# Moving four expert-weight splits from VectorE to GpSimd in the second quarter of a mixture-of-experts attention

## The chip, the cores and the metric

The kernel runs on the 8 cores of one Trainium2 chip. Each core computes a slice of the output of its own, with no exchange between them. The metric is the device time of the slowest core in microseconds (us). TensorE does the matmuls, VectorE, ScalarE and GpSimd the elementwise work, and SyncE (SP) issues the loads.

## The reference

Three blocks with residual connections on x (64 x 32 x 256): cross attention to a context of 257 keys, linear attention over random features, and a feed-forward block that begins with a mixture-of-experts attention. The change lies in that last attention. Cut to what matters:

```
gv = gate(x, Wsel_v)                      # per head 8 experts, sigmoid, the two best kept
v  = einsum('bsd,bhse,hedp->bhsp', x, gv, Wv)
att = softmax(q @ k.T / sqrt(64))         # q, k = rope(x Wq), rope(x Wk)
o  = att @ v
go = gate(x, Wsel_o)
out = einsum('bhsp,bhse,hepd->bsd', o, go, Wo)
```

There are 16 heads, 8 experts, 64 columns per head. Wv of a head is a 256 x 512 matrix (all experts side by side), Wo of a head a 512 x 256 matrix.

## The kernel before

The matmuls of this stage need more precision than one pass in the fast 32-bit format (fp32r) gives. So each operand is taken apart: ScalarE copies it to a rounded part ("hi"), and VectorE or GpSimd subtracts that from the raw value to get the rest ("lo"). A product is then three matmuls: hi x hi, hi x lo, lo x hi. The subtraction is called a split. For a weight matrix of one head it is one instruction of 128 x 1024 elements: `split_wv` (L1435) for the value weights, `split_wo` (L1440) for the output weights, and `split_wqk` for the query and key weights of a quarter.

The 16 heads are done in four quarters q of 4 heads h. A core has two tiles t of 128 tokens (OWN = 2). A step u = 2q + t does the 4 heads of a quarter for a tile, so there are 8 steps, and heads are counted n = 4u + h, from 0 to 31. The weights of a quarter serve two steps and their buffers are overwritten for the next quarter: value weights are rounded and split for quarter q+1 during the last tile of quarter q, output weights during the first tile of their own quarter.

Nothing is scheduled by a planner. Each engine has its own written program of the same loop over steps and heads, and waits on semaphores:

- TensorE, per head n: the value projection of head n (`project_v`), the sum of the attention times v for head n-1 (`sum_v`), the transpose of the gated result of head n-2 (`turn_o`, L1910), and the output projection of head n-3 (`project_out`). In an odd step's first two heads it also projects queries and keys for the next pair of steps, in its fourth head it computes the scores of the next step, and in the first head it turns the attention weights (`turn_att`, L1883).
- VectorE, per head: gates and sums v (L1758, L1762), and splits the transposed o of head n-2 (L1766). In the first quarter it also works out the gates for quarters 1 to 3 in pieces (`later_gates`, L1693 to L1720). In the fourth head it does the front of the next step's softmax (L1741, L1743), in the first head its back (L1748 to L1752). In odd steps it multiplies the projected queries and keys by the rotary tables (L1734), the second part only after GpSimd has rotated the first.
- GpSimd: gates o of head n-1 (`gate_o`, L1545), adds the rotary products (`rotate`, L1539), does the splits of even heads, and the query/key split.
- ScalarE: exponentials, roundings, and copies from PSUM.
- SP: loads, in a fixed order. A load into a raw weight buffer waits for the split that read it last.

The splits are counted in one semaphore for even heads and one for odd heads, and both TensorE and SP wait for these counts. TensorE waits for the value split of a head before that head's projection in the first tile of a quarter, and for the output split before the head's first output projection.

Of the kernel before, what the change touches and what calls it, by code (L numbers as in the profile page):

```python
# [22 lines left out]
OWN = TILES // CORES  # L23
# [1330 lines left out]
def mixture_attention(nc, io, g):  # L1354
# [5 lines left out]
    with ExitStack() as ctx:  # L1360
# [74 lines left out]
        def split_wv(engine, ops, q, h):  # L1435
            engine.wait_ge(wv_rounded, QHEADS * q + h + 1)
            ops.tensor_tensor(wv_lo[:, h], wv_raw[:, h], wv_hi[:, h].bitcast(F32), ALU.subtract).then_inc(wv_split[h % 2], 1)
# [95 lines left out]
        def _(pool):  # L1533
# [16 lines left out]
            def step(q, t, slot, first, last, final):  # L1550
                u = OWN * q + t
                par = slot % 2
                for h in range(QHEADS):
                    if h == 2 and par == 1 and not final:
                        rotate(u + 1, 1)
                    if h == 0 and not first:
                        gate_o(u - 1, QHEADS - 1)
                    if h > 0:
                        gate_o(u, h - 1)
                    if h == 1 and par == 1 and not final:  # L1560
                        rotate(u + 1, 0)
                    if first and h > 0:
                        split_wo(pool, nc.gpsimd, 0, h)
                    if q == 0 and t == 1 and h == 0:
                        for raw in (g.ff_b1_raw, g.ff_b2_raw):
                            ins = nc.gpsimd.memset(raw, 0.0)
                        ins.then_inc(g.ff_zeroed, 1)
                    if t == OWN - 1 and not final and h == 0:
                        split_wv(pool, nc.gpsimd, q + 1, 0)
                    if t == 0 and not first and h == 0:  # L1570
                        split_wv(pool, nc.gpsimd, q, 2)
                    if t == 0 and not first and h % 2 == 1:
                        split_wo(pool, nc.gpsimd, q, h - 1)
                    if t == OWN - 2 and h == 2 and not final:
                        split_wqk(pool, q + 1)

# [91 lines left out]
        def _(dve):  # L1668
# [103 lines left out]
            def step(q, t, slot, first, last, final):  # L1772
                u = OWN * q + t
                par = slot % 2
                for h in range(QHEADS):
                    n = QHEADS * u + h
                    if par == 1 and h in (1, 2) and not final:
                        rope_products(u + 1, h - 1)
                    if h == 0:
                        softmax_back(u)  # L1780
                    gate_v(u, h)
                    if not (first and h < 2):
                        split_o(n - 2, h)
                    if q == 0:
                        later_gates(n)
                    if t == 0 and not first and h % 2 == 1:
                        split_wo(dve, nc.vector, q, h)
                    if h == 3 and not last:
                        softmax_front(u + 1)
                    if last and h > 0:  # L1790
                        split_ff_bias(dve, h - 1)
                    if h == 3 and not first:
                        update_src(u - 1, (u - 1) % OWN, 1 - par)
                    if t == OWN - 1 and not final and h % 2 == 1:
                        split_wv(dve, nc.vector, q + 1, h)

            def later_gates(n):
# [565 lines left out]
```

## Time and profile before

| | |
|---|---|
| median of 3 runs | 677.05 us (675.19 to 677.67) |
| the profiled execution | 674.98 us, span of its slowest core 673.1 us |
| busy share of the span | TensorE 92%, VectorE 69%, ScalarE 60%, GpSimd 54% |
| mean granted TensorE clock, slowest core | 0.989 |
| load of a quarter's query/key weights, issue to landing | 5.3 us (median) |
| value-weight split | GpSimd 2.41 us, VectorE 1.22 us (medians) |

The expert attention takes the span from about 505 to 651 us, and each step some 15 to 20 us of it. The quarter that the change speaks of (steps 2 and 3) begins near 548 us and ends near 579 us. In the rows, "[1.49 <-DVE mo_att L1752]" says that the engine was idle for 1.49 us before the row and that VectorE's line 1752 ended the wait. PE is TensorE, DVE VectorE, ACT ScalarE, POOL GpSimd, SP SyncE.

### The profile page before, as it was taken

How to read it: one execution, taken by the hardware profiler on the slowest of the kernel's cores; microseconds unless marked ns; L12 is line 12 of the kernel's file. 1: busy time of each engine (PE TensorE's matmuls, PEld its weight loads, DVE VectorE, ACT ScalarE, POOL GpSimd, SP SyncE). 2: the span in 40 equal slices, each digit the busy share in tenths (PEclk: the TensorE clock that was granted, in tenths of full speed). 3: DMA queues.
4: the chain of work that ended last, by engine and by line, in shares of the span. 5: the costliest groups of instructions: out<-in, count | busy, mean ns of one | idle time of the engine just before them, and what ended most of it. 6: DMA issues, size and time to landing. Idle time of an engine off the chain costs nothing. (4 is left out here: it accounts for less than half of the span.)

```text
span 673.1 us, 23761 instructions; the slowest of 8 cores (668.5 to 673.1 us)
## 1 busy us (share of the span) xinstructions
PE 621.8 (92%) x9729; PEld 558.6 (83%) x9729; DVE 464.1 (69%) x1010; ACT 404.3 (60%) x902; POOL 362.6 (54%) x565
## 2 busy tenths in 40 slices
PE   3979999999999999999999999989787899999996
PEld 2878998989988989989899898977685778888776
DVE  2556766765766656567666675658769998888866
ACT  2667777677676676676767767654552343635451
POOL 5564663663655626447566474525208568686442
PEclk9989999999999999999999999999799899999999
DMA  6252132322322322221121212000047325242000
GB/s 180 47 128 69 45 96 63 82 71 80 85 58 77 94 55 59 50 67 45 51 61 52 61 42 59 13 12 2 2 147 262 109 80 191 90 161 94 2 1 17
DMA packets 42539, 49.85 MB, mean 74 GB/s; under 512 B 24184, under 2 KB 27964, under 8 KB 42432
## 3 DMA queue, kind: packets, MB, share of 16 engines
q1 hardware_dynamic: 42432, 48.33, 24.9%
q8 instruction: 79, 1.29, 0.8%
q14 instruction: 28, 0.23, 0.1%
HBM read 45.94 MB, written 0.33 MB: 69 GB/s over the span
## 5 line engine op out<-in xcount | busy, mean ns | idle before, releaser
L402 POOL TENSOR_TENSOR xa_ctx_lo<-xa_ctx_ring,xa_ctx_hi 128x516 fp32r<-128x516 f32 x64 | 82.4, 1288 | 97.6 <-ACT xa_ctx_hi L539 97.6
L565 ACT ACTIVATE xa_probs<-xa_score,xa_neg_max 128x257 f32<-128x257 f32 x256 | 103.2, 485 | 31.7 <-DVE xa_neg_max L736 31.7
L731 DVE SCALAR_TENSOR_TENSOR xa_kT_lo<-xa_kbank,xa_bk,xa_kT_hi 128x258 fp32r<-128x258 f32 x128 | 61.7, 483 | 52.2 <-ACT xa_kT_hi L552 48.6
L740 DVE COPY xa_probsT<-xa_ptrans 128x512 f32<-128x512 f32 x63 | 43.6, 692 | 73.0 <-PE xa_ptrans L1080 72.6
L1046 PE MATMUL xa_kbank<-xa_ctx_hi,xa_wk_hi 128*128 128x258 f32 x256 | 79.7, 311 | 8.0 <-issue 5.1
L552 ACT ACTIVATE xa_kT_hi<-xa_kbank,xa_bk 128x258 fp32r<-128x258 f32 x128 | 61.6, 484 | 40.7 <-PE xa_kbank L1046 40.1
L736 DVE TENSOR_REDUCE xa_neg_max<-xa_score 128x2 f32<-128x514 f32 x128 | 82.1, 683 | 0.2 <-PE xa_score L1072 0.2
L1080 PE MATMUL xa_ptrans<-ident,xa_probs 128*128 128x128 f32 x508 | 76.2, 272 | 2.3 <-ACT xa_probsT L569 1.6
L1059 PE MATMUL xa_vbank<-xa_wv_hi,xa_ctx_hi 128*128 128x256 f32 x256 | 77.2, 301 | 0.0
L1046 PE MATMUL xa_kbank<-xa_ctx_hi,xa_wk_lo 128*128 128x258 f32 x256 | 73.2, 286 | 0.0
L1046 PE MATMUL xa_kbank<-xa_ctx_lo,xa_wk_hi 128*128 128x258 f32 x256 | 73.0, 285 | 0.0
L1059 PE MATMUL xa_vbank<-xa_wv_hi,xa_ctx_lo 128*128 128x256 f32 x256 | 71.8, 281 | 0.0
L1059 PE MATMUL xa_vbank<-xa_wv_lo,xa_ctx_hi 128*128 128x256 f32 x256 | 71.7, 280 | 0.0
L558 ACT ACTIVATE xa_v<-xa_vbank 128x512 f32<-128x512 f32 x64 | 38.3, 598 | 43.2 <-PE xa_vbank L1059 43.2
L1080 PEld LDWEIGHTS xa_ptrans<-ident,xa_probs 128*128 128x128 f32 x508 | 58.6, 140 | 2.7 <-ACT xa_probsT L569 1.8
L1046 PEld LDWEIGHTS xa_kbank<-xa_ctx_hi,xa_wk_hi 128*128 128x128 f32 x256 | 49.2, 192 | 11.6 <-issue 10.1
L1545 POOL TENSOR_TENSOR mo_gated_o<-mo_o,mo_gate 128x512 f32<-128x512 f32 x32 | 36.6, 1144 | 33.0 <-ACT mo_o L1612 33.0
L1093 PEld LDWEIGHTS xa_vbank<-xa_v,xa_probsT 128*32 128x32 f32 x4096 | 41.3, 110 | 12.0 <-issue 7.9
L427 POOL TENSOR_TENSOR xa_last_part<-xa_v_last_rows,xa_probs 128x68 f32<-128x68 f32 x64 | 20.1, 314 | 57.3 <-issue 47.0
L1093 PE MATMUL xa_vbank<-xa_v,xa_probsT 128*32 128x17 f32 x4096 | 47.4, 186 | 2.4 <-issue 2.2
L1046 PEld LDWEIGHTS xa_kbank<-xa_ctx_lo,xa_wk_hi 128*128 128x128 f32 x256 | 49.6, 194 | 0.0
L1046 PEld LDWEIGHTS xa_kbank<-xa_ctx_hi,xa_wk_lo 128*128 128x128 f32 x256 | 49.3, 192 | 0.0
(373 smaller groups left out, 1811.8 us busy)
## 6 DMA issues: line engine op xcount, KB each, us to landing
xa_ctx_ring<-in_ctxT SPq DMA_DIRECT2D x64, 258.0 KB, 3.0
mo_wv_raw<-in_mo_wv SPq DMA_DIRECT2D x16, 512.0 KB, 4.3
mo_wo_raw<-in_mo_wo SPq DMA_DIRECT2D x16, 512.0 KB, 4.4
xa_o_rows<-xa_o_part SPq DMA_DIRECT2D x248, 8.0 KB, 1.7
xa_v_last_rows<-v_last_dram SPq DMA_DIRECT2D x64, 34.0 KB
mo_wqk_raw<-in_mo_wqk SPq DMA_DIRECT2D x4, 512.0 KB, 5.3
mo_wv_raw<-in_ff_w SPq DMA_DIRECT2D x4, 512.0 KB, 4.0
x<-in_x SPq DMA_DIRECT2D x14, 128.0 KB, 2.6
```

Source lines behind the costliest of these rows:

```text
L402: nc.gpsimd.tensor_tensor(ctx_lo[:, n % CTX_PARTS], ctx_ring[:, n % BPT], ctx_hi[:, n % CTX_PARTS].bitcast(F32), ALU.subtract).then_inc(ct ...
L552: nc.scalar.activation(kT_hi[:, n % 2, c], kbank[c][:, 0:KEY_COLS], ACT.Identity, bias=bk[:, c:c + 1]).then_inc(k_rounded[c], 1)
L558: nc.scalar.activation(v[:, n % 2, :, :, 0:HEAD_DIM], vbank[:, :].rearrange("p (c h d) -> p c h d", c=CH, h=HEADS), ACT.Copy).then_inc(v_c ...
L565: nc.scalar.activation(probs[:, n % 2, gr], score[:, gr, 0:KEYS], ACT.Exp, bias=neg_max[:, gr:gr + 1]).then_inc(probs_ready, 1)
L731: nc.vector.scalar_tensor_tensor(kT_lo[:, n % 2, c], kbank[c][:, 0:KEY_COLS], bk[:, c:c + 1], kT_hi[:, n % 2, c].bitcast(F32), ALU.add, AL ...
L736: nc.vector.tensor_reduce(neg_max[:, 2 * c:2 * c + 2], score[:, 2 * c:2 * c + 2, 0:KEYS], AX_X, ALU.max, negate=True).then_inc(max_ready, 1)
L740: nc.vector.tensor_copy(probsT[:, 1], ptrans[:, :]).then_inc(pT_copied[1], 1)
L1046: ins = nc.tensor.matmul(kbank[c][:, 0:KEY_COLS], w[:, d, feats], part[:, n % CTX_PARTS, d], start=(k == 0), stop=(k == 5))
L1059: ins = nc.tensor.matmul(vbank[:, c * DIM:(c + 1) * DIM], part[:, n % CTX_PARTS, d, keys], w[:, d], start=(k == 0), stop=(k == 5))
L1080: ins = nc.tensor.transpose(area[:, (2 * kc + gr) * P:(2 * kc + gr + 1) * P], probs[:, n % 2, 2 * c + gr, kc * P:(kc + 1) * P], g.ident[:, :])
L1093: ins = nc.tensor.matmul(heads_out[rows, gr], probsT[:, gr // 2, 2 * kc + gr % 2, rows], v[:, n % 2, kc, GROUP_HEADS * gr + j], start=(kc ...
L1545: nc.gpsimd.tensor_tensor(gated_o[:, h % 2].rearrange("p (e d) -> p e d", e=EXPERTS), o[:, h].unsqueeze(1).to_broadcast([P, EXPERTS, MOE_D ...
```

## The change

All weight splits of quarter 1 are done by GpSimd. Before, VectorE did those of the odd heads. Value splits of heads 1 and 3 stand now in the last head of step 1 and the second head of step 2, output splits of heads 1 and 3 in the third head of step 2 and the first head of step 3. Quarters 2 and 3 are as before.

```diff
@@ GpSimd, in step(), for h in range(QHEADS)
                     if t == 0 and not first and h == 0:
                         split_wv(pool, nc.gpsimd, q, 2)
+                    if t == OWN - 1 and q == 0 and h == 3:
+                        split_wv(pool, nc.gpsimd, 1, 1)
+                    if t == 0 and q == 1 and h == 1:
+                        split_wv(pool, nc.gpsimd, 1, 3)
                     if t == 0 and not first and h % 2 == 1:
                         split_wo(pool, nc.gpsimd, q, h - 1)
+                    if t == 0 and q == 1 and h == 2:
+                        split_wo(pool, nc.gpsimd, 1, 1)
+                    if t == 1 and q == 1 and h == 0:
+                        split_wo(pool, nc.gpsimd, 1, 3)
                     if t == OWN - 2 and h == 2 and not final:
                         split_wqk(pool, q + 1)
@@ VectorE, in step(), for h in range(QHEADS)
-                    if t == 0 and not first and h % 2 == 1:
+                    if t == 0 and q > 1 and h % 2 == 1:
                         split_wo(dve, nc.vector, q, h)
@@
-                    if t == OWN - 1 and not final and h % 2 == 1:
+                    if t == OWN - 1 and q > 0 and not final and h % 2 == 1:
                         split_wv(dve, nc.vector, q + 1, h)
```

On GpSimd, from the gatings of the end of step 1 to the query/key split of step 2, this stood in the program before:

```order
L1545 TENSOR_TENSOR mo_gated_o<-mo_o,mo_gate 128x512 x3
L1437 TENSOR_TENSOR mo_wv_lo<-mo_wv_raw,mo_wv_hi 128x1024
L1545 TENSOR_TENSOR mo_gated_o<-mo_o,mo_gate 128x512
L1442 TENSOR_TENSOR mo_wo_lo<-mo_wo_raw,mo_wo_hi 128x1024
L1545 TENSOR_TENSOR mo_gated_o<-mo_o,mo_gate 128x512
L1453 TENSOR_TENSOR mo_wqk_lo<-mo_wqk_raw,mo_wqk_hi 128x1024
```

In the changed program the same place on GpSimd reads:

```order
L1545 TENSOR_TENSOR mo_gated_o<-mo_o,mo_gate 128x512 x2
L1437 TENSOR_TENSOR mo_wv_lo<-mo_wv_raw,mo_wv_hi 128x1024
L1545 TENSOR_TENSOR mo_gated_o<-mo_o,mo_gate 128x512
L1437 TENSOR_TENSOR mo_wv_lo<-mo_wv_raw,mo_wv_hi 128x1024
L1545 TENSOR_TENSOR mo_gated_o<-mo_o,mo_gate 128x512
L1437 TENSOR_TENSOR mo_wv_lo<-mo_wv_raw,mo_wv_hi 128x1024
L1442 TENSOR_TENSOR mo_wo_lo<-mo_wo_raw,mo_wo_hi 128x1024
L1545 TENSOR_TENSOR mo_gated_o<-mo_o,mo_gate 128x512
L1442 TENSOR_TENSOR mo_wo_lo<-mo_wo_raw,mo_wo_hi 128x1024
L1453 TENSOR_TENSOR mo_wqk_lo<-mo_wqk_raw,mo_wqk_hi 128x1024
```

The three gatings at the start are of heads 5, 6 and 7, and a value split (mo_wv_lo) now stands between those of 6 and 7. Another stands behind head 8's, and an output split (mo_wo_lo) behind head 9's, ahead of the query/key split.

Further on GpSimd, from the query/key split of step 2 to the rotation of step 3 (mo_qk), this stood before:

```order
L1453 TENSOR_TENSOR mo_wqk_lo<-mo_wqk_raw,mo_wqk_hi 128x1024
L1545 TENSOR_TENSOR mo_gated_o<-mo_o,mo_gate 128x512
L1442 TENSOR_TENSOR mo_wo_lo<-mo_wo_raw,mo_wo_hi 128x1024
L1545 TENSOR_TENSOR mo_gated_o<-mo_o,mo_gate 128x512
L1437 TENSOR_TENSOR mo_wv_lo<-mo_wv_raw,mo_wv_hi 128x1024
L1545 TENSOR_TENSOR mo_gated_o<-mo_o,mo_gate 128x512
L1539 TENSOR_TENSOR mo_qk<-mo_same,mo_cross 128x2x128 x4
```

And now, at the same place on GpSimd:

```order
L1453 TENSOR_TENSOR mo_wqk_lo<-mo_wqk_raw,mo_wqk_hi 128x1024
L1545 TENSOR_TENSOR mo_gated_o<-mo_o,mo_gate 128x512
L1442 TENSOR_TENSOR mo_wo_lo<-mo_wo_raw,mo_wo_hi 128x1024
L1545 TENSOR_TENSOR mo_gated_o<-mo_o,mo_gate 128x512
L1437 TENSOR_TENSOR mo_wv_lo<-mo_wv_raw,mo_wv_hi 128x1024
L1442 TENSOR_TENSOR mo_wo_lo<-mo_wo_raw,mo_wo_hi 128x1024
L1545 TENSOR_TENSOR mo_gated_o<-mo_o,mo_gate 128x512
L1539 TENSOR_TENSOR mo_qk<-mo_same,mo_cross 128x2x128 x4
```

One more output split stands ahead of head 12's gating and of the rotation.

On VectorE, at the turn from step 1 to step 2, from the last gate instruction to the attention product of step 2, this stood before:

```order
L1720 TENSOR_TENSOR mo_gate<-mo_equal,mo_sigmoid 128x384
L1741 TENSOR_REDUCE mo_row_max<-mo_sbank 128x4
L1743 TENSOR_TENSOR mo_shifted<-mo_sbank,mo_row_max 128x128
L1770 TENSOR_TENSOR src<-mo_outbank,src 128x256
L1437 TENSOR_TENSOR mo_wv_lo<-mo_wv_raw,mo_wv_hi 128x1024
L1748 TENSOR_REDUCE mo_row_sum<-mo_exped 128x4
L1750 RECIPROCAL mo_inv_sum<-mo_row_sum 128x4
L1752 TENSOR_TENSOR mo_att<-mo_exped,mo_inv_sum 128x128
```

And now, on VectorE (its lines moved by 8 in the changed file):

```order
L1728 TENSOR_TENSOR mo_gate<-mo_equal,mo_sigmoid 128x384
L1749 TENSOR_REDUCE mo_row_max<-mo_sbank 128x4
L1751 TENSOR_TENSOR mo_shifted<-mo_sbank,mo_row_max 128x128
L1778 TENSOR_TENSOR src<-mo_outbank,src 128x256
L1756 TENSOR_REDUCE mo_row_sum<-mo_exped 128x4
L1758 RECIPROCAL mo_inv_sum<-mo_row_sum 128x4
L1760 TENSOR_TENSOR mo_att<-mo_exped,mo_inv_sum 128x128
```

The value split of head 3 (mo_wv_lo) is gone from between the update of src and the row sums. The other three splits leave VectorE's program in the same manner.

## Rows read from the trace of the kernel before

**Rows 1.** Busy time of each engine (instructions) in 552 to 570 us, clock, DMA.
```profile
552.00:570.00 18.00, 18.00 (x210) 15.32 (x209) 16.65 (x24) 7.70 (x14) 16.14 (x10) 1.00 0.65 229
```

**Rows 2.** VectorE in order of time: start us, duration us, instruction, [idle before].
```profile
535.26 1.22 DVE L1437 TENSOR_TENSOR mo_wv_lo<-mo_wv_raw,mo_wv_hi 128x1024 fp32r<-128x1024 f32 x1
...
543.64 0.55 DVE L1718 TENSOR_TENSOR mo_equal<-mo_first_best,mo_second_best 128x384 f32<-128x384 f32 x1
544.22 0.56 DVE L1720 TENSOR_TENSOR mo_gate<-mo_equal,mo_sigmoid 128x384 f32<-128x384 f32 x1
...
545.55 1.22 DVE L1437 TENSOR_TENSOR mo_wv_lo<-mo_wv_raw,mo_wv_hi 128x1024 fp32r<-128x1024 f32 x1
...
547.21 0.77 DVE L1752 TENSOR_TENSOR mo_att<-mo_exped,mo_inv_sum 128x128 f32<-128x128 f32 x1
...
552.22 3.22 DVE L1442 TENSOR_TENSOR mo_wo_lo<-mo_wo_raw,mo_wo_hi 128x1024 fp32r<-128x1024 f32 x1
...
569.35 1.76 DVE L1437 TENSOR_TENSOR mo_wv_lo<-mo_wv_raw,mo_wv_hi 128x1024 fp32r<-128x1024 f32 x1
571.74 0.69 DVE L1734 TENSOR_TENSOR mo_same<-mo_qkbank,mo_rope_same 128x512 f32<-128x512 f32 x1 [0.63 <-POOL mo_qk L1539]
```

**Rows 3.** TensorE in order of time, waits and transposes of gated heads.
```profile
548.03 0.33 PE L1883 MATMUL mo_sbank<-ident,mo_att 128*128 128x128 f32 x1 [1.49 <-DVE mo_att L1752]
...
557.55 0.66 PE L1910 MATMUL mo_gbank<-ident,mo_gated_o 128*128 128x128 f32 x4
...
562.07 0.66 PE L1910 MATMUL mo_gbank<-ident,mo_gated_o 128*128 128x128 f32 x4
...
575.78 0.66 PE L1910 MATMUL mo_gbank<-ident,mo_gated_o 128*128 128x128 f32 x4
```

**Rows 4.** GpSimd in order of time, 541 to 576 us.
```profile
541.42 1.28 POOL L1545 TENSOR_TENSOR mo_gated_o<-mo_o,mo_gate 128x512 f32<-128x512 f32 x1 [1.22 <-ACT mo_o L1612]
546.79 1.04 POOL L1545 TENSOR_TENSOR mo_gated_o<-mo_o,mo_gate 128x512 f32<-128x512 f32 x1 [4.09 <-ACT mo_o L1612]
...
550.95 1.04 POOL L1545 TENSOR_TENSOR mo_gated_o<-mo_o,mo_gate 128x512 f32<-128x512 f32 x1 [0.72 <-ACT mo_o L1612]
...
554.37 1.98 POOL L1545 TENSOR_TENSOR mo_gated_o<-mo_o,mo_gate 128x512 f32<-128x512 f32 x1
...
559.65 3.38 POOL L1442 TENSOR_TENSOR mo_wo_lo<-mo_wo_raw,mo_wo_hi 128x1024 fp32r<-128x1024 f32 x1
563.18 1.04 POOL L1545 TENSOR_TENSOR mo_gated_o<-mo_o,mo_gate 128x512 f32<-128x512 f32 x1 [0.15 <-ACT mo_o L1612]
564.18 2.41 POOL L1437 TENSOR_TENSOR mo_wv_lo<-mo_wv_raw,mo_wv_hi 128x1024 fp32r<-128x1024 f32 x1
568.29 1.04 POOL L1545 TENSOR_TENSOR mo_gated_o<-mo_o,mo_gate 128x512 f32<-128x512 f32 x1 [1.70 <-ACT mo_o L1612]
569.30 2.41 POOL L1539 TENSOR_TENSOR mo_qk<-mo_same,mo_cross 128x256 f32<-128x256 f32 x2
573.11 1.43 POOL L1539 TENSOR_TENSOR mo_qk<-mo_same,mo_cross 128x256 f32<-128x256 f32 x2 [1.40 <-DVE mo_cross L1734]
574.50 1.04 POOL L1545 TENSOR_TENSOR mo_gated_o<-mo_o,mo_gate 128x512 f32<-128x512 f32 x1
```

**Rows 5.** TensorE in order of time: the same work at either clock.
```profile
531.93 0.35 PE L1852 MATMUL mo_qkbank<-mo_x_hi,mo_wqk_hi 128*128 128x256 f32 x1 [1.85 <-DVE mo_cross L1734]
...
535.66 0.40 PE L1892 MATMUL mo_vbank<-mo_wv_hi,mo_x_hi 128*128 128x512 f32 x1
...
564.10 0.28 PE L1852 MATMUL mo_qkbank<-mo_x_hi,mo_wqk_hi 128*128 128x256 f32 x1
...
566.16 0.39 PE L1892 MATMUL mo_vbank<-mo_wv_hi,mo_x_hi 128*128 128x512 f32 x1
```

**Rows 6.** The query/key load of quarter 3: its issue and its rounding.
```profile
563.90 0.43 SPq L1423 DMA_DIRECT2D mo_wqk_raw<-in_mo_wqk  x1
...
583.50 1.04 ACT L1449 ACTIVATE mo_wqk_hi<-mo_wqk_raw 128x1024 fp32r<-128x1024 f32 x1
```

## The prediction

> **What bounds the kernel now.** I read the busy shares first, then the expert stage in stretches, then TensorE, VectorE, GpSimd and ScalarE in order of time from 530 to 580 us. In the page's shares TensorE leads with 92%, VectorE has 69%, GpSimd 54%. Inside the expert stage that splits in two. Up to the end of the first quarter (548 us) VectorE works without a pause and TensorE waits: its last wait there is 1.49 us for the attention weights of step 2 [rows 3]. From then on TensorE is the bound: in 552 to 570 us it is busy for 18.00 of 18.00 us at the full clock [rows 1], and VectorE and GpSimd have slack. So a microsecond taken off VectorE is worth something before 548 us, at most 1.49, and nothing behind it; a microsecond added to GpSimd costs nothing until one of its results comes later than TensorE asks for it. The four moved splits lie on both sides of 548.
>
> I count heads 0 to 31 over the eight steps (head 9 is the second head of step 2).
>
> **What leaves VectorE.** Two value-weight splits before 548: 1.22 us each at 535.26 and 545.55 [rows 2], each worth about 1.13 of VectorE's time (the starts behind them). The output-weight split at 552.22 lasts 3.22 us, its twin later and the rest lie where TensorE is the bound: nothing.
>
> **What enters GpSimd.** The same four splits at 2.41 us each (the split at 564.18) [rows 4], 2.37 from start to start. In order: one behind head 6's gating, in VectorE's busy time; one and two in step 2; one at the start of step 3. GpSimd's queue in steps 2 and 3 also holds each head's gating (1.04), the query/key split and the rotation for step 4.
>
> **The port the two engines share.** The rows show that a VectorE instruction with two SBUF inputs and a GpSimd instruction do not run together: VectorE's split at 552.22 ends 1.07 after GpSimd's earlier instruction ends at 554.37, and the gating that GpSimd starts at 554.37 lasts 1.98 for 1.04 [rows 2, 4]. The attention product at 547.21 lasts 0.77 and ends 0.15 after the gating of 546.79 [rows 2, 4]. The one that waited goes first at the hand-over. The Trainium skill, "SBUF — State Buffer", section "Who interferes with whom", says that whoever issues first holds the pair for the whole instruction and the other fully blocks; the trace agrees that nothing runs side by side. Read so that GpSimd's next instruction, already in its queue, counts as issued first, the rule would keep VectorE out at the hand-over, and the sum below would be 1.1 smaller (+2.5); the rows of 554.37 show the other order, and I go by them.
>
> *First quarter's end.* GpSimd's gating of head 6 starts at 541.42 [rows 4], fixed by TensorE through ScalarE, and is 1.00 long once nothing of VectorE is in its way. The new split then runs 542.4 to 544.8. VectorE's last two gate instructions, before at 543.64 and 544.22 (0.55 and 0.56) [rows 2], have two SBUF inputs. Whether the first gets in ahead or not (it can come up to 1.2 earlier, by the first split's 1.14 and a port wait), at least the second waits until 544.8 or a little later; both end near 545.8 instead of 544.78. That is 1.0 lost. Behind them the second VectorE split is gone, and the gating of head 7 is no longer in the way of the attention product: from the end of the gate instructions to the end of that product it was 547.98 - 544.78 = 3.20; now 3.20 - 1.13 - 0.48 (0.77 for 0.29) + 0.1 for the exponentials that it now waits for = 1.7. The product ends at 547.5 instead of 547.98: **0.5 of the 1.49 comes back**. The bounds are 1.49 (no collision) and nothing. But the gating of head 7 comes from ScalarE behind those exponentials, so it moves with the gate instructions: 547.8 instead of 546.79.
>
> *Steps 2 and 3 on GpSimd.* From there to the rotation of step 4 everything that GpSimd needs is ready, so it is a plain sum, against before [rows 4]. Before, 569.30 - 546.79 = 22.5. Start +1.0. Three splits added, 3 x 2.37 = +7.1. Idle time swallowed: 0.72 + 0.15 + 1.70 = -2.6. Port waits behind VectorE's output-weight splits that go: 1.98 - 1.04 and 3.38 - 2.41 = -1.9. Port waits that come: the attention product of step 3 finds GpSimd in a split and slips in behind it (0.15), and VectorE's remaining value split, before at 569.35 [rows 2], finds GpSimd in the last new split and goes next (1.1): +1.25. The rotation starts +4.8 late, at 574.1. It loses its own port wait (2.41 for 1.43): it ends at 575.6 instead of 571.7, +3.8 with the roundings.
>
> *What TensorE feels.* The transposes of the gated heads stand in TensorE's own order, in front of work that is ready. Head 9: TensorE would ask at 557.55 - 0.5 = 557.05, the gating ends at 557.9: 0.9 idle. Head 10: asked at 562.4, and the queue (output split, query/key split, gating) ends at 563.8: 1.4 idle; shift now +1.8. Then the rotation: VectorE's second product of step 4, which started at 571.74 right behind it [rows 2], waits for it, then the second rotation and head 13's gating come (573.11 and 574.50 [rows 4], ending 575.54), and TensorE's transpose at 575.78 [rows 3] had 0.24 to spare. So +3.8 - 0.24 = **+3.6 us at 576**, with the smaller stalls inside it. Behind that GpSimd has idle time again and TensorE remains the bound; nothing gives the 3.6 back.
>
> *Loads.* SP issues quarter 2's loads in order behind the splits. The last new split now ends near 572, so the next query/key load goes from 563.90 [rows 6] to about 572.5; with the page's 5.3 us it lands at 578, and ScalarE rounds it at 583.50 [rows 6] plus the shift. Hidden; it would cost only if the split slipped by another 8 us.
>
> **Sum.** Profiled execution 674.98 + 3.6 = 678.6 us. The median of the runs shown is 677.05, 2.1 above that execution; the same 3.6 on it gives 680.7, my forecast (+0.5%).
>
> The Trainium skill, "GPSIMD Engine Reference", opening, calls GpSimd the wrong engine for ordinary elementwise work, VectorE being roughly twice as fast. The rows agree (2.41 against 1.22); with the rule's factor of two the split would be 2.44 and the sum the same, so it speaks against this change as far as GpSimd's time is felt at all.
>
> **Rivals.**
> 1. *The clock falls too.* At 531.93, after an idle of 1.85, the granted clock went to its 1.2 GHz level: projection and first three matmuls took 535.66 - 531.93 = 3.73, the same work 566.16 - 564.10 = 2.06 at 2.4 GHz [rows 5]. The new idle stretches (0.9, 1.4, and some 1.8 in pieces at 574 to 579) could do the same once, now where TensorE is the bound: 3.6 + 1.7 = +5.3, 682.3 us. Against: each is shorter than 1.85.
> 2. *The port goes the other way.* The gate instructions get in ahead (head 7's gating on time, -1.0) and VectorE's split at 569.35 does not come ahead of GpSimd's gating (-1.1): +1.5, 678.6 us. For it: the first gate instruction and the new split come within 0.1 us of each other.
> 3. *Not slower: VectorE decides and GpSimd keeps up.* The wait of 1.49 goes entirely: 675.6 us. It decides if GpSimd's three splits of steps 2 and 3 fit: they may be no longer than (2.6 + 1.9 + 1.0 + 0.24) / 3 = 1.9 us each. Against: every GpSimd split in the rows is 2.37 or more. For: GpSimd's spans are called rough, and VectorE is the engine that had been late.
>
> **How the numbers follow.** Forecast 0.42 (own range +2.5 to +4.6), clock 0.22, port 0.20, not slower 0.16. With 0.5% as what a measurement can tell from no change (3.4 us): the clock case is slower; of the forecast 0.28 is over 3.4 and 0.14 under; the port case is within; of the last 0.10 is within and 0.06 faster. Slower 0.50, same 0.44, faster 0.06. The range runs from 676.6, which cuts off the last case, to 683.4, just over the clock case.
>
> **What would show it.** Right: in the changed trace a GpSimd split right behind head 6's gating with a VectorE gate instruction of over 2 us beside it; GpSimd without idle from head 7's gating to step 4's rotation; TensorE waiting for gatings of heads 9 and 10 (about 0.9 and 1.4); step 4's rotation about 3.8 later against the stage's start; TensorE's wait for the attention product of step 2 down from 1.49 to about 1. Wrong: no wait of TensorE on GpSimd in 556 to 580, or GpSimd splits under 2 us, or a shift at 576 that is gone at 640.

## The result and the profile after

The changed kernel takes 679.28 us (median of 20 runs) beside 676.50 us for the one before (20 runs): 1.0044 times as long, interval 1.003 to 1.0057, so 2.8 us more between the medians and 3.0 by the ratio. The forecast was 680.7 us, 0.5% over the median then shown. The profiled execution happened to be the fastest of the twenty, 676.7 us with a span of 674.9 us, so it shows 1.7 us of the change at its end and the rest must be read per core.

**Four places of the sum.** All four are on core 3, where step 1 begins 1.49 us earlier than in the trace before (its row of turned attention weights stands at 522.92 instead of 524.41); add 1.49 to compare a start with [rows 2 to 4]. VectorE in order of time (start us, duration us, instruction, [idle before]):

```profile
541.05 2.75 DVE L1726 TENSOR_TENSOR mo_equal<-mo_first_best,mo_second_best 128x384 f32<-128x384 f32 x1
543.84 0.56 DVE L1728 TENSOR_TENSOR mo_gate<-mo_equal,mo_sigmoid 128x384 f32<-128x384 f32 x1
...
545.83 0.29 DVE L1760 TENSOR_TENSOR mo_att<-mo_exped,mo_inv_sum 128x128 f32<-128x128 f32 x1
...
569.62 1.82 DVE L1437 TENSOR_TENSOR mo_wv_lo<-mo_wv_raw,mo_wv_hi 128x1024 fp32r<-128x1024 f32 x1
```

GpSimd in order of time:

```profile
540.99 2.40 POOL L1437 TENSOR_TENSOR mo_wv_lo<-mo_wv_raw,mo_wv_hi 128x1024 fp32r<-128x1024 f32 x1
546.40 1.04 POOL L1545 TENSOR_TENSOR mo_gated_o<-mo_o,mo_gate 128x512 f32<-128x512 f32 x1 [3.01 <-ACT mo_o L1620]
547.40 2.40 POOL L1437 TENSOR_TENSOR mo_wv_lo<-mo_wv_raw,mo_wv_hi 128x1024 fp32r<-128x1024 f32 x1
549.77 1.05 POOL L1545 TENSOR_TENSOR mo_gated_o<-mo_o,mo_gate 128x512 f32<-128x512 f32 x1
550.77 2.40 POOL L1437 TENSOR_TENSOR mo_wv_lo<-mo_wv_raw,mo_wv_hi 128x1024 fp32r<-128x1024 f32 x1
...
567.95 2.41 POOL L1442 TENSOR_TENSOR mo_wo_lo<-mo_wo_raw,mo_wo_hi 128x1024 fp32r<-128x1024 f32 x1
570.31 2.03 POOL L1545 TENSOR_TENSOR mo_gated_o<-mo_o,mo_gate 128x512 f32<-128x512 f32 x1
572.31 1.43 POOL L1539 TENSOR_TENSOR mo_qk<-mo_same,mo_cross 128x256 f32<-128x256 f32 x2
```

TensorE, every wait of the same stretch and the start of step 4 (its row of turned attention weights at 583.70):

```profile
546.18 0.33 PE L1891 MATMUL mo_sbank<-ident,mo_att 128*128 128x128 f32 x1 [1.06 <-DVE mo_att L1760]
556.60 0.66 PE L1918 MATMUL mo_gbank<-ident,mo_gated_o 128*128 128x128 f32 x4 [0.81 <-POOL mo_gated_o L1545]
562.33 0.66 PE L1918 MATMUL mo_gbank<-ident,mo_gated_o 128*128 128x128 f32 x4 [1.16 <-POOL mo_gated_o L1545]
576.44 0.31 PE L1910 MATMUL mo_obank<-mo_v,mo_attT 32*32 32x64 f32 x8 [0.55 <-DVE mo_v L1770]
577.62 0.66 PE L1918 MATMUL mo_gbank<-ident,mo_gated_o 128*128 128x128 f32 x4 [0.87 <-POOL mo_gated_o L1545]
583.70 0.27 PE L1891 MATMUL mo_sbank<-ident,mo_att 128*128 128x128 f32 x1
```

Four things stand in these rows: the port collision at 541 (a gate instruction of 2.75 us for 0.55 before [rows 2], beside a GpSimd split that starts 0.06 earlier); GpSimd without a gap from 546.40 to 573.7, where before it had 0.72, 0.15 and 1.70 idle [rows 4]; VectorE's split at 569.62 going in ahead of GpSimd's gating of 570.31 (2.03 for 1.04); and TensorE, which before waited nowhere in 552 to 570 [rows 1] and in fact nowhere from step 2 to step 4, waiting 0.81, 1.16, 0.55 and 0.87.

**The eight cores.** The metric is the slowest of eight, so each number is taken per core: from the row of turned attention weights (mo_sbank<-ident,mo_att) of one step to that of a later one. Steps 1 to 2 hold the gain, steps 2 to 4 the loss. "Fall" says that the granted clock went to its 1.2 GHz level for a while in that stretch.

| us | before | after |
|---|---|---|
| step 1 to 2, no fall | 23.7 (cores 2, 6) | 21.9 to 22.1 (cores 1, 2, 4, 6) |
| step 1 to 2, early fall | 23.6 to 23.7 (cores 0, 3, 5, 7) | 23.2 to 23.3 (cores 0, 3, 5, 7) |
| step 1 to 2, late fall | 23.8 (cores 1, 4) | none |
| step 2 to 4, no fall | 33.8 (all) | 37.5 (cores 1, 3, 4, 5, 6) |
| step 2 to 4, fall | none | 39.0 (cores 0, 2, 7) |
| step 1 to 4 | 57.4 to 57.6 | 59.4 to 59.6 (1, 4, 6), 60.7 to 60.8 (3, 5), 61.0 (2), 62.3 (0, 7) |
| step 4 to the next block, median | 69.25 | 69.25 |

In step 1 a fall comes at one of two places. An early one lies right behind TensorE's idle of 1.84 us, which every core of both kernels has. A late one begins some 9 us further on, behind shorter pieces (0.50 and 0.87 us); here it is on core 1 before, in the columns told below:

```profile
538.00:540.00 2.00, 2.00 (x33) 1.96 (x22) 1.97 (x4) 0.17 (x1) 0.14 (x1) 0.59 0.00 0
```

Two things stand there that the sum did not have. First, the early fall in step 1 is in both kernels, behind the same idle of 1.84 us; before it cost nothing (23.6 with it, 23.7 without), after it costs 1.3. Second, on three cores the clock falls again at the end of step 3. The granted clock by stretches (busy us of TensorE, its weight loads, VectorE, ScalarE and GpSimd, then PEclk, DMA share, GB/s), after, first core 3 with the fall and core 1 without it in step 1:

```profile
530.00:535.00 5.00, 4.51 (x18) 3.90 (x18) 4.90 (x9) 0.00 (x0) 1.43 (x2) 0.66 0.02 7
...
531.00:536.00 5.00, 4.51 (x38) 3.93 (x39) 4.90 (x9) 1.47 (x3) 1.43 (x2) 1.00 0.01 4
```

then core 0, where it falls in step 3, and core 3, where it does not:

```profile
573.00:578.00 5.00, 4.83 (x83) 4.43 (x84) 4.12 (x10) 1.68 (x3) 1.12 (x2) 0.67 0.01 3
...
573.00:578.00 5.00, 3.58 (x30) 2.82 (x30) 4.16 (x7) 2.13 (x5) 3.60 (x6) 1.00 1.00 397
```

Core 3 stayed at the full level through the same four waits as core 0 (its rows above; core 0 waited 0.55 and 0.87 in the same places).

The early fall in step 1 goes together with the port. On all four cores that had it, the gate instruction took 2.74 to 2.77 us; on the four others 0.85, as on core 1, where TensorE and so GpSimd's gating ran earlier and the new split was well under way (VectorE's row, then GpSimd's):

```profile
542.69 0.85 DVE L1726 TENSOR_TENSOR mo_equal<-mo_first_best,mo_second_best 128x384 f32<-128x384 f32 x1
```

```profile
540.40 2.73 POOL L1437 TENSOR_TENSOR mo_wv_lo<-mo_wv_raw,mo_wv_hi 128x1024 fp32r<-128x1024 f32 x1
```

### The profile page after: what moved, and what is told of

Read it like the earlier page. It is cut to its first block and busy times, and to the rows that moved or that the text cites. A ratio compares the mean times of both kernels' runs of the same rounds, so it can differ in the third digit from the quotient of the medians.

```text
span 674.9 us, 23761 instructions; the slowest of 8 cores (672.0 to 674.9 us)
## 1 busy us (share of the span) xinstructions
PE 622.8 (92%) x9729; PEld 559.2 (83%) x9729; DVE 459.2 (68%) x1006; ACT 403.9 (60%) x902; POOL 369.7 (55%) x569
## 5 line engine op out<-in xcount | busy, mean ns | idle before, releaser
L731 DVE SCALAR_TENSOR_TENSOR xa_kT_lo<-xa_kbank,xa_bk,xa_kT_hi 128x258 fp32r<-128x258 f32 x128 | 61.7, 484 | 52.3 <-ACT xa_kT_hi L552 49.0
L427 POOL TENSOR_TENSOR xa_last_part<-xa_v_last_rows,xa_probs 128x68 f32<-128x68 f32 x64 | 20.1, 314 | 57.8 <-issue 47.1
L1093 PEld LDWEIGHTS xa_vbank<-xa_v,xa_probsT 128*32 128x32 f32 x4096 | 41.4, 110 | 12.0 <-issue 7.9
```

What stands on the lines that cost most here:

```text
L731: nc.vector.scalar_tensor_tensor(kT_lo[:, n % 2, c], kbank[c][:, 0:KEY_COLS], bk[:, c:c + 1], kT_hi[:, n % 2, c].bitcast(F32), ALU.add, AL ...
L1093: ins = nc.tensor.matmul(heads_out[rows, gr], probsT[:, gr // 2, 2 * kc + gr % 2, rows], v[:, n % 2, kc, GROUP_HEADS * gr + j], start=(kc ...
```

## The experiments

The measure in all of them is the one of the table, in short 1→2, 2→4, 1→4, and for the whole stage 1→end, beside the ratio of the time to that of the kernel before. Where eight cores agree the measure is good to about 0.1 us; the ratio has some 0.2% to either side. The measure is from the one profiled execution of each run, the ratio from all its executions. The edits are against the kernel before if not said otherwise.

**Experiment 1: the collision alone.** One GpSimd subtraction of 128 x 1024 (of the rotary tables, into scratch), at the place of the first new split; everything else stays.

```diff
+                    if t == OWN - 1 and q == 0 and h == 3:
+                        extra()      # gpsimd 128 x 1024 into scratch
```

> The kernel before, with one GpSimd subtraction of 128 x 1024 more (operands nothing else uses) behind head 6's gating, where the changed kernel has its first new split. Nothing leaves VectorE. Theory (the shared port): VectorE's last two gate instructions, one of them over 2 us long, end about 1.3 us later than in before (they arrive later here than in the changed kernel); TensorE's wait for the attention product of step 2 grows from 1.49 to about 2.8; GpSimd's own queue has idle time enough behind it. Ratio to before 1.0019 (+1.3 us). Rival (the first new split costs nothing, GpSimd was idle there): 1.000, both gate instructions 0.55 us.

Measured: 678.96 beside 675.25 us, 1.0053 (1.0038 to 1.0068). Six cores have 1→4 of 57.8 to 57.9 (+0.3), cores 3 and 5 have 61.0 and 61.2. These two are the ones with the early fall in step 1, and there the gate instruction met the new one (cores 0 and 6 have a late fall and lost nothing by it). GpSimd and VectorE on core 3, then GpSimd and VectorE on core 0:

```profile
544.91 2.40 POOL L1386 TENSOR_TENSOR mo_scratch<-mo_rope_same,mo_rope_cross 128x1024 f32<-128x1024 f32 x1
...
545.89 1.84 DVE L1726 TENSOR_TENSOR mo_equal<-mo_first_best,mo_second_best 128x384 f32<-128x384 f32 x1
```

```profile
538.23 2.70 POOL L1386 TENSOR_TENSOR mo_scratch<-mo_rope_same,mo_rope_cross 128x1024 f32<-128x1024 f32 x1
...
540.52 0.83 DVE L1726 TENSOR_TENSOR mo_equal<-mo_first_best,mo_second_best 128x384 f32<-128x384 f32 x1
```

What follows: the collision is real and costs VectorE time with no split added for TensorE to wait on, but how much depends on the core's phase (how far GpSimd's gating has got when the gate instruction comes), 0.3 us on six cores and over 3 on two. Of the 3 us on those two cores 2.2 and 2.5 lie behind the collision, in 2→4 (36.1 and 36.3 for 33.8). There TensorE's wait for the attention product had grown to 2.81 and 2.75 us, and right behind it the clock fell again, on these two cores alone (granted 0.57 in 546 to 550 us on core 5). Core 3, the slowest of this execution, has another 2.5 us ahead of the edit, from step 0 to 1 (17.9 for 15.4), with a clock fall there. The ratio is three times what was expected and no smaller than that of the whole change. So the time of the slowest core does not say how the loss divides between the collision and the later queue; the measure per core and experiment 2 do.

**Experiment 2: the change without its first split.** The value split of head 1 stays on VectorE, the other three go to GpSimd.

```diff
# VectorE, against the changed kernel
-                    if t == OWN - 1 and q > 0 and not final and h % 2 == 1:
+                    if t == OWN - 1 and not final and h % 2 == 1 and (q > 0 or h == 1):
```

> The change without its first split: the value split of head 1 stays on VectorE, the other three move to GpSimd. Theory (GpSimd's queue in steps 2 and 3 sets the loss, its start the last 1.0 of it): gating of head 7 starts on time, TensorE's wait for the attention product of step 2 is under 0.2, it waits for gatings of heads 9, 10 and 13, and the loss is 1.0 smaller than the change's: +2.2 us, ratio 1.0033. Rival (the collision at the port in step 1 is the loss): ratio 0.998 to 1.000.

Measured: 678.10 us, 1.0051 (1.0026 to 1.0076). 1→4 is 59.6 to 60.3, median 59.8, +2.3 as expected; the ratio is over the expected 1.0033, within its interval, and not below that of the change. The wait for the attention weights of step 2 is 0 to 0.2 on all cores, and 1→2 is 22.1 to 22.4 on six of them, with an early fall or none. On cores 6 and 7, which have a late fall, 1→2 is 23.5 and 2→4 36.8. So without the collision the whole wait of [rows 3] goes and the early fall costs nothing, a late one 0.5 by step 4, while 2→4 stays at 37.5 on the six. The rival, that the collision is the loss, is out; what is lost there is GpSimd's queue in steps 2 and 3.

**Experiment 3: only the two value splits move.** The output splits are back on VectorE.

```diff
# GpSimd, against the changed kernel
-                    if t == 0 and q == 1 and h == 2:
-                        split_wo(pool, nc.gpsimd, 1, 1)
-                    if t == 1 and q == 1 and h == 0:
-                        split_wo(pool, nc.gpsimd, 1, 3)
```

> The change without its two output splits, which stay on VectorE; both value splits are on GpSimd. Theory (queue): one split less between head 9's gating and step 4's rotation, two less in all. By the same sum TensorE waits 1.0 to 1.6 us for head 9's gating (VectorE's output split now takes the port once ahead of it) and no more for head 10's or for the rotation: +0.7 to +1.5 us, ratio 1.0010 to 1.0022. Rival (it is the value splits, late for TensorE's projections, that cost): as slow as the change, 1.0044.

Measured: 677.87 us, 1.0044 (1.0026 to 1.0062). 1→4 has a median of 58.5, +1.0 as expected (59.2 and 60.5 on cores 6 and 3, where the clock fell in step 2), and 2→4 is 36.5 for 37.5. TensorE waits 1.4 for head 9's gating, no more for head 10's or the rotation, and 0.6 for the attention product of step 3. So the output splits are 1.0 of the 3.7 that steps 2 to 4 lose; the value split of head 3 in step 2 and the late start are enough for the rest. The ratio is that of the change, which is the rival's number and above the expected 1.0022; but the rival's reason, TensorE waiting for late value splits, stands in no row, and what speaks for the queue is again the measure per core.

**Experiment 4: shorter splits.** The change, with the three new splits of steps 2 and 3 only half as wide (512 of 1024 columns, 1.30 us each).

```diff
+        def split_half(lo, raw, hi, split, h):
+            nc.gpsimd.tensor_tensor(lo[:, h, 0:512], raw[:, h, 0:512], hi[:, h, 0:512].bitcast(F32), ALU.subtract).then_inc(split[h % 2], 1)
```

> The changed kernel with the three new GpSimd splits of steps 2 and 3 on half of their columns (512 of 1024; the other half of these three lo parts is left from the quarter before): some 1.2 us each, same places, same waits, same number of instructions. Theory (GpSimd's time in the queue; break-even at 1.9 us per split): TensorE waits for no gating, step 4's rotation is about on time, and the gain at the attention product of step 2 remains: -0.4 to 0 us, ratio 0.9994 to 1.000. Rival (the loss comes from the hand-overs and waits themselves, or from the later loads): still above 1.002.

The other half of those lo parts is left as it was. Measured: 677.00 us, 1.0019 (1.0002 to 1.0037), above the expected 1.000 and just under what the rival asked for; single runs go from 673.60 to 684.64. Six cores have 2→4 of 34.1 to 34.2 against 37.5: what remains is 0.3. On them 1→4 is 57.4 (early fall in step 1) or 56.2 (none), no longer than before. The loss in 2→4 fell by 3.3 us for three splits shortened by 1.1 each, so the queue is felt in full down to this width. But cores 1 and 5 have 2→4 of 41.2 and 41.4. VectorE on core 1, then GpSimd on core 1:

```profile
559.94 7.87 DVE L1766 TENSOR_TENSOR mo_att<-mo_exped,mo_inv_sum 128x128 f32<-128x128 f32 x1
```

```profile
559.73 1.07 POOL L1548 TENSOR_TENSOR mo_gated_o<-mo_o,mo_gate 128x512 f32<-128x512 f32 x1
560.73 2.41 POOL L1442 TENSOR_TENSOR mo_wo_lo<-mo_wo_raw,mo_wo_hi 128x1024 fp32r<-128x1024 f32 x1
563.07 1.07 POOL L1548 TENSOR_TENSOR mo_gated_o<-mo_o,mo_gate 128x512 f32<-128x512 f32 x1
564.07 2.37 POOL L1437 TENSOR_TENSOR mo_wv_lo<-mo_wv_raw,mo_wv_hi 128x1024 fp32r<-128x1024 f32 x1
566.37 1.29 POOL L1445 TENSOR_TENSOR mo_wo_lo<-mo_wo_raw,mo_wo_hi 128x512 fp32r<-128x512 f32 x1
```

A product that takes 0.29 us alone (the 545.83 row above) is on record for 7.87, past four hand-overs, until GpSimd has nothing more to run; TensorE waited 5.14, and the clock fell besides (granted 0.50 in 566 to 572 us). In this execution core 1 set the time. On core 0 it got in at the first one. VectorE and GpSimd there:

```profile
557.28 1.05 DVE L1766 TENSOR_TENSOR mo_att<-mo_exped,mo_inv_sum 128x128 f32<-128x128 f32 x1
```

```profile
557.14 1.03 POOL L1548 TENSOR_TENSOR mo_gated_o<-mo_o,mo_gate 128x512 f32<-128x512 f32 x1
558.14 2.45 POOL L1442 TENSOR_TENSOR mo_wo_lo<-mo_wo_raw,mo_wo_hi 128x1024 fp32r<-128x1024 f32 x1
```

Both products arrived 0.1 to 0.2 us behind the start of a gating. What decides between the two outcomes is open, and so is how often it happens in other executions.

**Experiment 5: one more.** The change plus one more GpSimd subtraction behind the last new split.

```diff
# GpSimd, against the changed kernel
                     if t == 1 and q == 1 and h == 0:
                         split_wo(pool, nc.gpsimd, 1, 3)
+                        extra()
```

> The changed kernel with one more GpSimd subtraction of 128 x 1024 (operands nothing else uses) behind the last new split, at the start of step 3: 2.4 us more in the queue. Theory (GpSimd's queue sets step 4's rotation): the whole of it is felt: from TensorE's turn of the attention weights of step 1 to that of step 4, where before took 57.5 us and the change 60.8 (medians of the eight cores), this takes 63.1; ratio to before about 1.008. Rival (the loss is a fixed cost of what left VectorE or of the clock): as the change, 60.8 and 1.0044.

Measured: 680.41 beside 675.75 us, 1.0069 (1.0042 to 1.0096). 2→4 is 39.8 on all eight cores, 2.3 above the 37.5, one subtraction from start to start. 1→4 is 61.7 to 61.8 or 63.0, by the fall in step 1, with a median of 61.8 where 63.1 was expected: fewer cores fell in step 1 than in the change's trace, and the fall in step 3 cost nothing here. The waits of TensorE on core 0:

```profile
554.19 0.66 PE L1925 MATMUL mo_gbank<-ident,mo_gated_o 128*128 128x128 f32 x4 [0.81 <-POOL mo_gated_o L1551]
559.92 0.66 PE L1925 MATMUL mo_gbank<-ident,mo_gated_o 128*128 128x128 f32 x4 [1.15 <-POOL mo_gated_o L1551]
572.30 0.66 PE L1925 MATMUL mo_gbank<-ident,mo_gated_o 128*128 128x128 f32 x4 [2.22 <-POOL mo_gated_o L1551]
```

and the clock behind them, with the page's columns as above:

```profile
573.00:578.00 5.00, 5.00 (x30) 3.96 (x28) 3.76 (x6) 1.25 (x2) 3.07 (x4) 0.66 0.38 132
```

Behind the idle of 2.22 the clock fell on eight of eight cores, and yet no core is longer than another. The slow stretch lies beside GpSimd's chain (rotation, VectorE's second product, rotation, gating), whose end is what TensorE would have waited for at 577.5 anyway. This fits GpSimd's sum setting the end of step 3, and a fall costing only where TensorE has nothing to wait for behind it.

**Experiments 6 to 8: the same wait, met without GpSimd.** If the gain is VectorE's time before 548 and the loss is GpSimd's queue, a split should stay on VectorE and only be moved behind the wait. Experiment 6 puts the value split of head 3 behind head 0 of step 2.

```diff
# VectorE
+                    if t == 0 and q == 1 and h == 0:
+                        split_wv(dve, nc.vector, 1, 3)
...
-                    if t == OWN - 1 and not final and h % 2 == 1:
+                    if t == OWN - 1 and not final and h % 2 == 1 and not (q == 0 and h == 3):
```

> The kernel before with one edit on VectorE alone: the value split of head 3 of quarter 1 goes from the end of step 1, ahead of the softmax of step 2, to behind the first head of step 2, where TensorE is the bound. GpSimd as before. Theory: all that was to be had of the change is TensorE's wait of 1.49 for the attention product of step 2; it goes to under 0.3 and nothing is put in its place: 56.1 us from turn to turn instead of 57.5, ratio 0.9980 (-1.4 us). Rival (clock and port decide there): 0.999 to 1.001.

Measured: 675.78 beside 675.75 us, 0.9997 (0.9982 to 1.0013). The wait goes and 1→2 is 22.2 (-1.45, as expected), but 2→4 is 35.4 (+1.5) and nothing remains. The time is its rival's. The moved split met GpSimd's own value split, and then delayed the gating behind it. TensorE's waits in 2→4, 1.3 us in all where before had none, are for VectorE's sums of v and splits of o (0.39, 0.37, 0.18 and 0.38 on core 5), so VectorE is late there. VectorE and GpSimd on core 5:

```profile
544.84 2.92 DVE L1437 TENSOR_TENSOR mo_wv_lo<-mo_wv_raw,mo_wv_hi 128x1024 fp32r<-128x1024 f32 x1
```

```profile
544.28 2.39 POOL L1437 TENSOR_TENSOR mo_wv_lo<-mo_wv_raw,mo_wv_hi 128x1024 fp32r<-128x1024 f32 x1
546.64 2.02 POOL L1545 TENSOR_TENSOR mo_gated_o<-mo_o,mo_gate 128x512 f32<-128x512 f32 x1
```

Experiment 7 does the same for the wait of 1.0 us at the start of step 7: the last output split moves behind head 0 of step 7, on top of experiment 6.

```diff
+                    if last and h == 0:
+                        split_wo(dve, nc.vector, q, 3)
-                    if t == 0 and not first and h % 2 == 1:
+                    if t == 0 and not first and h % 2 == 1 and not (final and h == 3):
```

> The late value split, and also the output split of the last head of quarter 3, which VectorE did ahead of the softmax of step 7 while GpSimd held the port (3.0 us), moved behind that softmax. Theory: TensorE's wait of 1.0 for the attention product of step 7 (on all eight cores of before) goes too: ratio 0.9965 (-2.4 us). Rival (the last stage waits for something else): as the late value split alone.

Measured: 675.02 us, 0.9983 (0.9962 to 1.0003). The wait is 0.0 on all cores, and step 4 to the end takes 68.0 instead of 69.25: 1.2 back, kept. The ratio is short of the expected 0.9965, and its interval just reaches one. 1→2 is 22.2 to 22.3 on four cores and 23.4 to 23.5 on four with a late fall; their 2→4 is 35.4 on the first four and 34.2 on the others, so that 1→4 is 57.5 to 57.7 on all, as before.

Experiment 8 adds the other direction: the value split of head 0 goes from GpSimd to VectorE, in the third head of step 1.

```diff
# GpSimd, then VectorE, on top of experiment 7
-                    if t == OWN - 1 and not final and h == 0:
+                    if t == OWN - 1 and q > 0 and not final and h == 0:
                         split_wv(pool, nc.gpsimd, q + 1, 0)
...
+                    if u == 1 and h == 2:
+                        split_wv(dve, nc.vector, 1, 0)
```

> As the run with the late output split, and the value split of head 0 of quarter 1 goes the other way, from GpSimd to VectorE's third head of step 1. In before it held the port for 2.2 us against a gate instruction while VectorE was the bound, and on VectorE it costs 1.13. Theory: TensorE's wait of 1.85 for the rotary products in step 1 goes mostly, the attention product of step 2 comes 1.1 earlier again: ratio 0.9948 (-3.5 us), some more where the clock then stays up. Rival (VectorE is full there, so its own 1.13 eats the gain): 0.9965.

Measured: 673.34 us, 0.9967 (0.9950 to 0.9984), the rival's 0.9965 and not the expected 0.9948. 1→2 is 21.2, 2→4 still 35.4, 1→4 56.6. A split more on VectorE and one less on GpSimd in the very stretch where VectorE is the bound took another 1.0 us off. The rows show the port behind it. VectorE and GpSimd on core 3 of the kernel before, then VectorE on core 3 of this run:

```profile
526.19 2.77 DVE L1706 TENSOR_TENSOR mo_ranked<-mo_equal,mo_rank 128x384 f32<-128x384 f32 x1
```

```profile
526.16 2.38 POOL L1437 TENSOR_TENSOR mo_wv_lo<-mo_wv_raw,mo_wv_hi 128x1024 fp32r<-128x1024 f32 x1
```

```profile
522.21 0.55 DVE L1706 TENSOR_TENSOR mo_ranked<-mo_equal,mo_rank 128x384 f32<-128x384 f32 x1
```

The gate instruction is 2.2 us shorter without the GpSimd split beside it, the split costs VectorE 1.1, and the difference is the 1.0. It is the same collision that the change added a second time at 541. TensorE's idle of 1.84 us in step 1 is gone on all eight cores; its wait for the attention weights of step 2 is back at 1.0 on seven, as VectorE is still the last there.

**Experiments 9 and 10: out of the port's way.** The moved value split of experiment 6 now stands directly behind the attention product of step 2, ahead of GpSimd's value split.

```diff
# VectorE, at the head of the loop body
                         softmax_back(u)
+                    if t == 0 and q == 1 and h == 0:
+                        split_wv(dve, nc.vector, 1, 3)
                     gate_v(u, h)
```

> As the run with the late value split, but the split stands directly behind the attention product of step 2 and ahead of the first head's gating, where GpSimd has just one gating (1.04) or nothing to do, instead of behind that head, where it waited 1.8 us for GpSimd's value split and delayed the gatings behind it. Theory (what the late split gave at the turn it lost again at the port): VectorE's split lasts 1.2 to 1.4 us, TensorE's small waits in step 2 (0.39, 0.37, 0.18, 0.38) go but for one of about 0.35: from turn to turn of steps 1 and 4 56.4 us instead of 57.5, ratio 0.9985. Rival (TensorE's pace in step 2 depends on something else): 57.5.

Measured: 674.87 beside 675.39 us, 0.9987 (0.9974 to 1.0001). The split lasts 1.22 for the 2.92 of experiment 6, and 1→4 is 57.1 on five cores, 57.4 on three; expected was 56.4. That is nearer its rival's 57.5, and the interval of the ratio holds one. A third of the loss of experiment 6 in 2→4 is gone on the five cores; the three have a late fall. What the rest of it is stays open.

Experiment 10 is experiment 8 with the split in this place.

> The run with all three edits, with the value split of head 3 directly behind the attention product of step 2. Theory: 1.1 us more than that run gave: 55.5 us from turn to turn of steps 1 and 4, 123.5 to the feed-forward block; ratio to before 0.995. Rival: as that run, 0.9967.

Measured: 672.89 beside 675.39 us, 0.9963 (0.9947 to 0.9979). 1→2 21.2 to 21.3, 2→4 34.8 to 34.9, 1→4 56.0 to 56.2 on all eight cores; expected was 55.5, and half of the 1.1 hoped for came. The interval of the ratio holds both the expected 0.995 and the rival's 0.9967. VectorE on core 6:

```profile
545.04 0.29 DVE L1752 TENSOR_TENSOR mo_att<-mo_exped,mo_inv_sum 128x128 f32<-128x128 f32 x1
545.25 1.22 DVE L1437 TENSOR_TENSOR mo_wv_lo<-mo_wv_raw,mo_wv_hi 128x1024 fp32r<-128x1024 f32 x1
```

It beats both kernels: 2.5 us under the one before, with no clock fall in either stretch on any core. By the measure the parts are 1.2 behind step 4 (experiment 7), about 1.0 for the split taken off GpSimd (experiment 8), and the rest, up to 0.5, for the value split of head 3 in its new place.

**Experiment 11: the change again**, to see whether the three cores with the fall in step 3 are always the same.

> The changed kernel once more, for TensorE's clock: in its first trace the granted clock fell in step 3 to 4 on three of eight cores (39.0 us from turn to turn of steps 2 and 4 instead of 37.5), in the run with one more split, with longer waits, on none. Theory (the waits only open the chance, and where the fall comes varies from execution to execution): between 0 and 4 cores with 39.0, the rest with 37.5; ratio 1.003 to 1.006. Rival (something of the core itself): again cores 0, 2 and 7 and no others.

Measured: 680.76 beside 675.39 us, 1.0072 (1.0046 to 1.0098). 2→4 is 39.0 to 39.1 on cores 2, 5 and 6 and 37.4 to 37.5 on the others, again exactly where the clock fell; before it was cores 0, 2 and 7. So it is three of eight in each of two executions, changing with the execution, with the same program and waits. The ratio lies above the 1.003 to 1.006 that was expected, with overlapping intervals.

## Why the prediction came out as it did

*What leaves VectorE, 2 x 1.13.* Right on core 3: the gate instruction of 541.05 comes 1.10 earlier than its twin of 543.64 [rows 2], and from the end of the gate instructions to the end of the attention product it is 1.72 us (544.40 to 546.12) for the 1.7 of the sum.

*The collision, 1.0 lost, 0.5 of the 1.49 back.* On core 3, the one that the rows came from, it came as worked out: the gate instructions ended at 544.40, 545.9 on the clock of the trace before (545.8 forecast); the wait was 1.06 for 1.49. On the four cores without the fall in step 1 the gate instruction lost 0.3 and 1→2 shortened by 1.8. The prediction took one core's phase for all; that the same step runs in different phases stands in the trace before too (early, late or no fall), but not in its time. This is the term that was mis-sized, by 1.3 us on half of the cores, in the kernel's favour.

*GpSimd's plain sum, rotation +4.8 late, end +3.8.* Measured +4.5 and +3.5 on core 3 (572.31 + 1.49 - 569.30 for the start, 573.74 + 1.49 - 571.71 for the end). Part of the difference is the attention product of step 3, which slipped in behind another instruction than supposed and cost 0.06 for 0.15, and splits of 2.33 to 2.36 from start to start for 2.37. The three new splits lasted 2.38 to 2.41, as [rows 4] had it.

*What TensorE feels: 0.9, 1.4, then +3.6.* Measured 0.81, 1.16, and 0.55 with 0.87; step 4 begins 3.3 later on core 3 against the start of step 1 (583.70 - 522.92 = 60.8, before 581.87 - 524.41 = 57.5). Nothing came back later: 69.25 in both.

*Loads.* The query/key load went from 563.90 to 570.76 and was rounded at 585.33, with 583.50 before [rows 6]; TensorE waited for no load. Right.

*"The one that waited goes first at the hand-over."* This is the step that failed as a statement, though its uses here held (VectorE's split of 569.62 did go ahead). Experiment 4 shows the same product go in at the first hand-over on one core and at none of four on another. The Trainium skill, "SBUF — State Buffer", section "Who interferes with whom", has the shared port pair as an exclusive lock. The traces agree that nothing runs side by side; the 7.87 us says that a VectorE instruction that has arrived can stay out over several GpSimd instructions that were started after it, so the +2.5 of the other reading was not to be ruled out by the row of 554.37 alone.

*Rival 1, the clock.* It was held to be an alternative, against which spoke that each idle piece was under 1.85. It happened beside the forecast, on 3 of 8 cores in each of two executions, behind idle pieces of 0.55 and 0.87 with 1.16 before them, and cost 1.5 there (39.0 for 37.5; the prediction had 1.7). The argument from the length of one piece failed. It should have been a term with a share of cores, not a rival with a chance.

*Rival 2, the port the other way.* Neither of its halves came as told: VectorE's split did come ahead of the gating, on core 3. On the four cores without a fall, though, the gate instruction met only the end of the new split and the effect was of the size that this rival had for its first half (1.3 for 1.0).

*Rival 3, GpSimd keeps up if its splits are under 1.9 us.* Its condition was not met (2.4). But the 1.9 is too high: its sum leaves out the late start of 1.0 and the port waits of 1.25 that the forecast counts beside it. With them it is (5.74 - 2.25) / 3 = 1.2 us, an estimate. Experiment 4 bears that out: at 1.30 us 0.3 of the loss in 2→4 is left, and 3.3 went for 3 x 1.1 us.

*Why the time was near all the same.* Per core the change costs 2.0, 3.2, 3.5 or 4.8 us, a median of 3.2; the forecast of 3.6 was one path of four. The slowest of eight cores and the median of many runs gave 2.8 us in this measurement and 5.4 in experiment 11. The forecast of 680.7 also stands on a median of three runs that is 0.55 above that of twenty. So the mechanism in steps 2 to 4 (+3.7 on every core without a fall) carried the forecast, and two errors beside it, a gain of 1.3 missed on four cores and a loss of 1.5 missed on three, pulled in opposite directions. That they did is luck.

## What to carry to other kernels

Before moving work to the slower engine of a pair that shares a port, sum its queue up to the first result that the bound engine asks for: here three instructions of 2.4 us in 26 us of a queue with 2.6 us idle cost 3.7 us, and one more cost its full 2.3. Look at the opposite move too: a split taken off GpSimd where VectorE is the bound gained 1.0 us, since it had kept VectorE waiting for 2.2 us and costs it 1.1. Reordering on the busy engine, to just behind the instruction that is waited for, gains only where that engine then has slack: 1.2 us at step 7, but at step 2 almost nothing (0.1 to 0.5), where TensorE is the bound and VectorE, with the moved split, comes late for it. Read such a stretch on all cores: one that always takes the same time can hide several phases, and the change uncovers them.

## What was not expected of the hardware

- A VectorE product of 0.29 us was held 7.87 us (7.89 on core 5 in the same run) by five GpSimd instructions in a row, started 0.2 us behind the first of them; on the other cores of the same execution it took 0.97 to 1.05. The waits of this kind that I read in the other kernels ended at the first hand-over.
- The granted clock fell behind idle pieces of TensorE of at most 1.2 us on 3 of 8 cores, and not on the others with the same pieces; behind 2.22 us it fell on 8 of 8; behind 1.84 us in step 1 on 4 of 8, before and after. Before, two more cores fell later in the same step. Taken over stretches of 2 us, one minus the granted clock sums to 1.7 us in each of these falls; of that 0 to 1.5 us reached the end, by what TensorE would have waited for behind it.
